# Moving two POOL differences, two ACT output copies and one layer-norm scale in a pipelined transformer block

## The diff under test

POOL issues difference 0 ahead of the scaling at s = 2 and difference 1 behind it; both stood behind it, at s = 2 and 3. ACT issues the last output copy ahead of logarithms 4; it stood behind them. Where a pass has q units, ACT issues x2's rstd behind the first of them; it stood ahead of all.

```diff
-        DIFFERENCES_AT = {2: 0, 3: 1, 6: 2, 7: 3}
+        DIFFERENCES_AT = {0: 0, 2: 1, 6: 2, 7: 3}
         MOMENTS1_AT = 7
+        RSTD2_AT = 1
...
                 if 1 in now:
                     power(it + 1, 0, "exp")
-                    logs(it + 1, 4)
                 if 0 in now:
                     out_turned(it, 3)
-                for n in range(5, G if 1 in now else 5):
+                for n in range(4, G if 1 in now else 4):
                     logs(it + 1, n)
-                if 0 in now:
+                if 0 in now and 2 not in now:
                     rstd(rstd2, mv2, mv2_ready, it, rstd2_ready, rstd_order(it, 2))
                 for u in range(8 if 2 in now else 0):
+                    if u == RSTD2_AT and 0 in now:
+                        rstd(rstd2, mv2, mv2_ready, it, rstd2_ready, rstd_order(it, 2))
                     qk_raw(it + 2, u)
```

## The program it belongs to

```python
h = concatenate([tok(x), txt], axis=1)             # 64 x 82 x 256, float32
h = h + attn(layernorm(h))
h = h + ffn(layernorm(h))                          # silu(x wg) * (x wu), then wd

def attn(x):                                       # 16 heads of 16
    q, k, v = split(x @ w_qkv.T + b_qkv)
    cos = l2norm(q) @ l2norm(k).T
    s = (1 + arccos(clip(cos))) ** -3.2
    n_r, n_c = s.sum(-1), s.sum(-2)                # rows, columns
    p = s / (n_r[:, None] * n_c[None, :])
    p = p / p.sum(-1, keepdims=True)
    return (p @ v) @ w_out.T + b_out
```

## Where the time went without the edit

| what | us |
|---|---|
| median of 3 runs (lowest, highest) | 1024.88 (1022.31, 1027.13) |
| profiled execution, own time / span of the trace | 1027.75 / 1025.8 |
| PE busy | 799.0 (78%) |
| ACT busy | 665.5 (65%) |
| DVE busy | 629.0 (61%) |
| POOL busy | 495.5 (48%) |

### Its profile

One profiled execution on the slowest core, in us unless ns is written; L12 is line 12 of the kernel. 1 busy time (PEld: TensorE's weight loads), 2 busy tenths in 40 slices (PEclk: granted clock), 3 DMA queues, 4 the chain that ended last, 5 costly groups with the idle time before them and its releaser, 6 DMA issues.

```text
span 1025.8 us, 17686 instructions
## 1 busy us (share of the span) xinstructions
PE 799.0 (78%) x7154; PEld 659.0 (64%) x7154; DVE 629.0 (61%) x1369; ACT 665.5 (65%) x706; POOL 495.5 (48%) x433
## 2 busy tenths in 40 slices
PE   4979552665287989789879978987889799779878
PEld 3844221553166777677758866876777588668677
DVE  0565642451585588478757866796588478656562
ACT  0212120378988788778876897788788879868120
POOL 3032333366455456455664665555556553652221
PEclk9989665668568999899999999999999999979889
DMA  9730001100001100010010001001000000010000
GB/s 300 276 107 0 1 11 33 62 1 31 1 1 32 32 2 27 32 31 2 28 43 21 2 28 62 1 28 32 31 2 27 32 1 2 27 32 2 27 1 27
DMA packets 23313, 36.88 MB, mean 36 GB/s; under 512 B 1424, under 2 KB 20496, under 8 KB 23104
## 3 DMA queue, kind: packets, MB, share of 16 engines
q1 hardware_dynamic: 21344, 29.40, 8.6%
q0 software_dynamic: 1888, 6.36, 1.9%
HBM read 30.05 MB, written 10.75 MB: 40 GB/s over the span
## 4 chain that ended last, share of the span: by engine, by line
ACT 25%; PE 23%; DVE 22%; POOL 8%; issue 4%; DVEq 1%; DMA 0%; SPq 0%; ACTq 0%; POOLq 0%
PE ps L1388 10%; DVE key_mass L1206 7%; POOL scores L903 6%; ACT scores L1016 4%; PE ps L1450 3%; ACT scores L1037 3%; ACT scores L1034 3%; ACT ln_one_plus_cos L985 3%; ACT scores L986 3%; DVE stats L1120 2%; PE ps L1406 2%; PE ps L1352 2%; ACT scores L1019 2%; DVE scores L1172 2%; DVE oT L1188 1%
## 5 line engine op out<-in xcount | busy, mean ns | idle before, releaser
L903 POOL TENSOR_TENSOR scores<-ln_one_plus_cos,scores 82x1312 f32<-82x1312 f32 x64 | 189.9, 2988 | 94.0 <-ACT scores L986 60.5
L1172 DVE TENSOR_SCALAR scores<-ps 82x1312 f32<-82x1312 f32 x64 | 96.4, 1506 | 19.5 <-PE ps L1323 19.3
L1388 PE MATMUL ps<-x2T,w_gate_up 128*128 128x328 f32 x384 | 93.8, 326 | 14.5 <-DVE oT L1188 11.4
L1206 DVE TENSOR_REDUCE key_mass<-scores 82x16 f32<-82x1312 f32 x64 | 95.2, 1488 | 12.5 <-ACT scores L1037 12.5
L1388 PE MATMUL ps<-x2T_lo,w_gate_up 128*128 128x328 f32 x384 | 90.6, 318 | 5.5 <-DVE x2T_lo L1150 5.5
L1016 ACT ACTIVATE scores<-scores 82x2624 f32<-82x2624 f32 x32 | 76.3, 2390 | 27.7 <-POOL scores L903 27.6
L1028 ACT ACTIVATE oT<-ps 128x328 f32<-128x328 f32 x96 | 42.3, 440 | 80.0 <-PE ps L1388 79.7
L896 POOL TENSOR_TENSOR v_weighted<-v_weighted 82x256 f32<-82x256 f32 x64 | 38.9, 613 | 110.0 <-DVE v_weighted L1209 110.0
L1388 PE MATMUL ps<-x2T,w_gate_up_lo 128*128 128x328 f32 x384 | 90.4, 317 | 0.0
L985 ACT ACTIVATE ln_one_plus_cos<-scores 82x1312 f32<-82x1312 f32 x64 | 82.7, 1292 | 9.1 <-POOL scores L903 7.5
L918 POOL CAST hidden_high<-oT 128x328 fp32r<-128x328 f32 x64 | 29.4, 459 | 115.3 <-DVE oT L1192 115.3
(11 more groups left out here) (201 smaller groups left out, 2081.2 us busy)
## 6 DMA issues: line engine op xcount, KB each, us to landing
h_in<-tokens SPq DMA_DIRECT2D x8, 640.0 KB, 4.4
h_bias<-tokens SPq DMA_DIRECT2D x8, 640.0 KB, 4.4
out<-h SPq DMA_DIRECT2D x8, 640.0 KB, 3.4
tokens<-in_txt SPq DMA_DIRECT2D x1, 4928.0 KB, 37.5
patches<-in_patches SPq DMA_DIRECT2D x1, 2304.0 KB, 23.2
patches<-in_patches SPq DMA_DIRECT2D x1, 1536.0 KB, 17.5
h_in<-tokens SPq DMA_DIRECT2D x8, 128.0 KB, 4.3
h_bias<-tokens SPq DMA_DIRECT2D x8, 128.0 KB, 4.4
```

The source lines that it names most:

```text
L903: pool.tensor_tensor(sc[0:S, s, :], lnp[0:S, s % 2, :], sc[0:S, s, :], ALU.subtract).then_inc(x_ready, 1)
L1172: dve.tensor_scalar(sc[0:S, s, :].rearrange("p (b n) -> p b n", b=4), ps[0:S, 0:4, 0:2 * PAIR], -1.0 + COS_EPS, 1.0 - COS_EPS, ALU.max, AL ...
L1206: dve.tensor_reduce(mass[0:S, k % 2, at], sc[0:S, 2 * k + i, :].rearrange("p (h q) -> p h q", q=S), AX.X, ALU.add).then_inc(mass_ready, 1)
L1388: last = pe.matmul(bank(b, HALF), w_[:, c, feats], x_[:, c, toks], start=(n == 0), stop=(n == len(terms) - 1))
```

## Expected

ACT was taken to set the pace of a pass where the change acts, with POOL inside its chain. Six passes at 3.1 us (19 us) plus about 1 us in the next: 1024.9 - 20 = 1005 us, range 998 to 1013.

## Timing with the edit

Faster: a run takes 1.4% less time than it did.

The changed kernel takes 1010.09 us (median of 4 runs, 1009.72 to 1011.69) where the kernel before takes 1024.55 (4 runs, 1022.31 to 1027.13): a ratio of 0.9861, 95% interval 0.9835 to 0.9887. It is faster by 14 us; 20 were forecast. One output copy changes its place, the last one, as the diff shows; the title's "two" is a slip.

What follows compares the result with a forecast made beforehand.

Steps and rivals of the forecast that it cites:

- One difference leaves the chain ahead of tanh: ACT's tanh of pair 0: one of two POOL differences is done before the second scaling, so tanh starts 2.9 us earlier.
- About 1 us of that reaches the late logarithms, less 0.4 us for the copy: ACT: DVE and PE pace the attention outputs between; logarithm 4 starts near 510.3 instead of 510.81, the last ends near 521.3.
- The moments are ready before the logarithms end: x2's moments, behind the last output copy: about 3 us earlier, so ready for rstd near 522.2; ACT had idled 2.70 us.
- Units 1 to 7 come about 3.1 us earlier than before, and so does everything behind them: ACT's q stage: rstd's 0.45 us counted between units 0 and 1; 6 passes x 3.1 = 19 us.
- The next pass, without q units, gains about 1 us: The pass after the six that hold all three stages: about 1 us gained, for 20 us in all.
- faster pieces only meet another wait: ACT at the moved rstd: moments no earlier than 524.5, q units stall behind, about 1022 us; within 0.5% given 0.05.

## Afterwards

### Why the prediction was right in direction and 5 us too low

The main cause: the moved difference and the moved output copy together bring q unit 1 of a pass 3.8 us earlier (82.49 us after the pass's first cast of x2, DVE's start of the feed-forward, instead of 86.31). In the pass compared, 2.1 us of that reach the next pass (93.34 us from cast to cast instead of 95.46), and the rest is given back because TensorE's granted clock drops to 0.50 in the q stage, where TensorE multiplies the eight q units. The kernel goes from 1024.55 to 1010.09 us. With that clock held by extra matmuls in TensorE's two waits, the same change takes 996.12 us; that is 14 us below the changed kernel (13 when each is set against the kernel before that was measured beside it), nearly as much again as the change itself won.

The time fell inside the forecast range partly by luck: the forecast put unit 1 at 3.1 us earlier, 0.7 too little, and had no term at all for the clock behind it, which cost 1.7 us in the pass compared. The two errors offset in part. From cast to cast the five passes of the two traces gained 4.0, 2.1, 1.2, 2.4 and 1.1 us, 2.15 in the mean where 3.1 were forecast; the 4.0 holds a slow q stage of the kernel before.

**One difference leaves the chain ahead of tanh: right.** Tanh's wait was forecast to shrink by 2.9 us. It went from 3.21 to 0.25 us, and the scaling behind the new first difference kept its place in the pass.

**About 1 us of that reaches the late logarithms, less 0.4 us for the copy: right in kind, a little low.** Logarithm 4 was forecast 0.5 us earlier; it came 1.06 us earlier in the pass. With the differences moved alone it came 1.5 us earlier, with the copy moved alone 0.3 us later. Of the 2.95 us that tanh starts earlier, ACT spends 1.1 us in three new waits for TensorE's attention outputs (0.27, 0.24 and 0.60 us), as the forecast had it in kind.

**The moments are ready before the logarithms end: right, with more slack than forecast.** The moments were forecast about 3 us earlier and came 5.4 us earlier, counted in the pass (they end at 510.62 us, and rstd starts at 513.08). TensorE now waits only 0.54 us for the last copy instead of 2.91, and its clock stays at 1.00 there, so the three projections behind it take 2.86 us instead of 4.49. The forecast had counted only the shift of the copy.

**The move of rstd behind the first q unit: worth nothing.** The forecast had no sum of its own for it. With rstd put back ahead of all q units the kernel takes 1010.53 us. Since the moments now end before the last logarithm, rstd waits at neither place, and x2 is normalised long before TensorE turns it (by 515.64 us, against 523.58).

**"Units 1 to 7 come about 3.1 us earlier than before, and so does everything behind them": this step failed.** Unit 1 comes 3.8 us earlier, but what is behind it doesn't follow. TensorE is done with q units 0 to 3 early and must wait for ACT to free a PSUM bank: 2.27 us idle instead of 1.03. The granted clock fell from 1.00 to 0.50 in that wait, the level of 1.2 GHz, and stayed there for some 6 us; the head sums behind unit 4 took 1.32 us instead of 0.76. Over the six passes of the profiled execution, unit 1 to the cast of x2 took 1.5 to 2.7 us more than the 9.15 us of a pass at full clock, 12.6 us in sum. That is about the size of what the two filled waits bring back, 13 to 14 us. (The kernel before loses 2.8 us in the same way, in the first two of its six passes.) That the clock and not ACT's order costs this time shows in one execution with one wait filled: of six passes with the same work and waits, the three that kept the clock took 9.13 to 9.14 us from unit 1 to the cast, the other three 10.45 to 10.63.

**"The next pass, without q units, gains about 1 us": right.** It took 82.67 us from cast to cast instead of 83.79.

**Which part pays: settled only in part.** With the copy moved alone the kernel takes 1023.88 us, a gain of 2 us: it wins 2.4 us a pass at unit 1 and loses it again to the clock. With the differences moved alone it takes 1015.96 us, with runs at either 1009 to 1011 or 1021 to 1022. The one profiled, of 1021.78 us, wins 1.4 us a pass at unit 1 and loses it again to the clock: its last four passes with q units take as long as before (95.49 to 95.72 us from cast to cast, against 95.47 to 95.67). In the executions profiled each part alone pays for a slow q stage, and together they win 3.8 us and pay about the same loss once. But the two lower runs of the differences alone are as fast as the whole change, so the differences alone may bring the whole gain in some executions; that is not settled. With the differences alone and the projection's wait filled, the kernel took 1003.03 us and its four runs lay within 1.7 us; the whole change with its two waits filled took 996.12 us on the same chip.

**The rival, "faster pieces only meet another wait", holds by half.** It expected the stall in ACT at rstd. The stall was TensorE's, and its price was not the wait itself but the clock behind it.

Open: the lower runs of the differences alone have no trace. Their mean granted clock, 0.900 against 0.886 and 0.888 in the slower ones, says that TensorE spent less time at the low clock, but not in which stretches. Why the clock falls behind a wait in one pass and not behind the same wait in another is not shown. The kernel before with its own waits filled was not run, so what the change would be worth between two kernels at full clock is not measured.

### What to carry to other kernels

When a change lets TensorE arrive earlier at a wait whose end moves less, cost the matmuls behind that wait at the low clock as well as at the full one, and read the granted clock of every stretch of before, since a change can move the slow stretch rather than remove it. Moves that pay the same loss don't add up: here the copy alone won 2.4 us a pass at q unit 1 and only 2 us in the whole kernel. Judge such moves together and apart, over several runs each. If a stage is slow for its clock alone, a few matmuls into unused PSUM columns tell it in one run, and here they were worth nearly as much as the reordering.

### What the runs showed of the hardware that was not expected

- The length of a wait alone doesn't tell whether the clock falls. With the one wait filled, six passes have the same wait of 1.37 to 1.39 us ahead of the head sums; in three of them these took 0.76 us and in the others 1.16, 1.32 and 1.32. The kernel before waits 1.04 to 1.06 us ahead of its head sums in all six passes; in four they took 0.76 us, in two 1.32 and 0.90. With the differences moved alone, waits of 1.05 and 1.04 us in the q stage ended at a granted clock of 0.50.
- Whole stretches read a granted clock of 0.50 or 1.00 (figures between are means over both), and with two bursts of extra matmuls a pass, 1.59 and 1.15 us, the q stage stayed at 1.00. The Trainium skill, TensorE: Matmul & The Clock Gate, Part 1, says that the array's clock has two states, that the slow one is the default, and that activity releases it. The traces agree on the two states, and the bursts fit what it says of activity; no run here shows which state is the default.
- Runs of one kernel can differ by 12 us on one chip: the differences alone took 1021.78 and 1021.03 us at a mean granted clock of 0.886 and 0.888, and 1009.46 and 1010.89 at 0.900. With a wait filled, on another chip, four runs took 1002.87 to 1004.58 us at 0.905 to 0.906. The Trainium skill, TensorE: Matmul & The Clock Gate, Part 1, says that the number of slow matmuls at a kernel's start differs between runs of one kernel. The six passes with equal waits show such a difference in the middle of one.
- The extra matmuls cost nothing that shows: 13 of them took 1.59 us inside a wait of 2.27 us, and those ahead of the head sums left 0.40 us of the wait. Unit 1 came 82.48 and 82.54 us after the cast with them, 82.49 without.
